# Two transformer layers with routed experts on one core: the first attention steps of layer two and six of eight final additions moved in among granule turns

## The chip, the cores and the metric

The kernel runs on one core of one Trainium2 chip. A core has five engines that run their own instruction streams and meet only at semaphores: PE (TensorE, matrix products; its weight loads are listed apart as PEld), DVE (VectorE), ACT (ScalarE), POOL (GpSimd) and SP (SyncE, which here only issues DMAs). The metric is the device time of one execution in microseconds. Before the change it is 1631.62 us, the median of three runs (1628.56 to 1633.24).

## The reference

The input is 32 sequences of 256 tokens with 128 features. There are two layers; each adds a causal attention and then a feed-forward part with 8 experts, of which every token uses two.

```python
x = L0_attn_encodings                                   # (32, 256, 128)
x = x + _L0_attn_ref(_layernorm(x), ...)                # 16 heads of 8
x = x + _L0_ffn_ref(_layernorm(x), ...)                 # top 2 of 8 experts, relu, biases
x = x + _L1_attn_ref(_layernorm(x), ...)
x = x + _L1_ffn_ref(_layernorm(x), ...)                 # top 2 of 8 experts, silu(x@w0) * (x@w1)
```

The two picks of each token are weighted with a softmax. All of it is float32; precision is kept by splitting operands into a high and a low half (`xt_hi`, `xt_lo`).

## The kernel before

`X` holds all tokens in SBUF for the whole program. Each layer has two stages.

The attention stage is a software pipeline over 32 batches (one sequence each). One step of it has 12 slots; in a step every engine works on several batches of different age. `at(k)` is the batch k steps back. In layer two the batch of a step is taken one step later, and the step before it adds the expert results of layer one to `X`: POOL does this in slot 7 (L624, two additions from `y_back`, which SP loads from `back_dram` at L418). Then a batch goes through its statistics on DVE (slot 0), the reciprocal root on POOL (L559, L564, slot 0), the normalisation on ACT (L699, slot 1), a transposition on PE (slot 3), the query and key projections on PE (L952, slot 5), and their high and low halves on ACT (L739) and DVE (L1234). SP then copies the halves into the stacked layouts `kz` and `q_stack` with 15 DMAs per batch (L437, L401). The scores of that batch (L859, L861 on PE, the maximum at L1183 on DVE) start in slot 6 of the following step.

Near the end of attention, the tokens are sorted by expert: rows go to `rows_dram` and are read back in granules of 256 rows that belong to one expert. The feed-forward stage is a pipeline over 72 granules. In turn t granule t is transposed (L1056), granule t-1 is split (ACT L776, DVE L1425), granule t-2 is multiplied with the up weights (L1026 in layer one, L1024 in layer two), granule t-3 is transposed again (L1035), granule t-4 goes through the down weights (L1047), and granule t-5 is scaled on ACT (L786, into `y_row`) and scattered by POOL to `back_dram` with two indirect DMAs (L647). `y_row` has three buffers, so ACT waits in each turn until the granule three turns older has landed in `back_dram`. Layer one has an addition of the down bias on DVE (L1421) between L1047 and L786. In layer two DVE copies (L1429) and multiplies by the gate half (L1436).

`EARLY = 26` batches are routed first; their granules come before all others, so at most 59 granules hold them. The first 17 turns are already laid among the last attention steps by the table `TURN_AT`. Turns 72 to 76 only drain the pipeline. When the 72 granules of layer one are done, SP loads the weights of layer two (L384, L387, 1 MB each) and then waits for all scatters before it loads `y_back` for batch 0.

After layer two's granules SP waits for all scatters, then loads the expert results in eight parts of 1 MB (L494, two DMAs each) into three buffers in `probs`; DVE adds them to `X` (L1446, L1448), and SP stores each part of 512 KB (L497):

```python
for i in range(BATCHES // 4):
    if i >= RING:
        sp.wait_ge(last_ok, i - RING + 1)
    for s in range(PICKS):
        sp.dma_start(back4[i % RING][:, s, :, :], back_view[s][...]).then_inc(last_in[i % RING], 16)
for b in range(0, BATCHES, 4):
    sp.wait_ge(last_ok, b // 4 + 1)
    sp.dma_start(out_view[...], X[...]).then_inc(stored, 16)
```

The order of everything is written out by hand; no scheduler is involved. Turns that are not in the table stand in a loop of 12 turns.

Of the kernel before, what the change touches and what calls it, by code (L numbers as in the profile page):

```python
# [17 lines left out]
ALU = mybir.AluOpType  # L18
# [8 lines left out]
P = 128  # L27
# [36 lines left out]
FILL_AT = 19  # L64

# [17 lines left out]
def pipeline(eng, count, deepest, slots, work, also=None, unroll=RING, done=0, static=0):  # L83

    first = max(deepest, static)
    while (count - first) % unroll:
        first += 1
# [3 lines left out]
    with eng.Fori(0, (count - first) // unroll) as loop:  # L93
# [3 lines left out]
    for i in range(count, count + deepest):  # L97
# [6 lines left out]
def run(eng, count, blocks, last):  # L104
# [3 lines left out]
    for layer, (attention, prepare, table, feed_forward) in enumerate(blocks):  # L108
# [19 lines left out]
        pipeline(eng, count, 8 + layer, ATTN_SLOTS, after_combine if layer else shifted, with_attention)  # L128
        pipeline(eng, GRANULES, 8, 1, feed_forward, unroll=UNROLL, done=len(turns), static=LAST_STATIC + 1)
    last()  # L130


def build(nc, w, x_dram, out_dram):
    BATCHES = x_dram.shape[0]
    with ExitStack() as ctx:
# [101 lines left out]
        back4 = [p_flat[:, a:a + 2048].rearrange("p (s t d) -> p s t d", s=PICKS, d=D) for a in (0, 2048, 4096)]  # L237
# [15 lines left out]
 
        def up_flat(k, part):

            return ((q_flat, s_flat), (k_flat, z_flat))[k][part]
# [41 lines left out]
        last_in = [sem(f"last_in{r}") for r in range(RING)]  # L298
# [72 lines left out]
        def _(sp):  # L371
# [26 lines left out]

            def sp_queries(b, part):
# [4 lines left out]
            for layer in range(2):  # L404
                base = layer * BATCHES

                def step(at, slot):
                    b = at(0)
                    if layer and b.exists:
                        if b.least == 0:  # L410
                            for r in range(RING):
# [9 lines left out]
                    if b.exists:  # L421
# [4 lines left out]

                        for part in (0, 1, 2):
# [52 lines left out]
                if layer == 0:  # L480

                    sp.wait_ge(F["raw_ok"], GRANULES)
                    load_up(raw_up, w["up"][1][0], up_in)
                    sp.wait_ge(F["y_ps"], GRANULES)
                    load_down(1)
            for r in range(RING):
                sp.wait_ge(written[r], 2 * 32 * (GRANULES // RING))
            sp.wait_ge(F["y_ps"], 2 * GRANULES)
            sp.wait_ge(F["y_ok"], 2 * GRANULES)
            for i in range(BATCHES // 4):  # L490
                if i >= RING:
                    sp.wait_ge(last_ok, i - RING + 1)
                for s in range(PICKS):
                    sp.dma_start(back4[i % RING][:, s, :, :], back_view[s][:, i * 4 * TILES:(i + 1) * 4 * TILES, :]).then_inc(last_in[i % RING], 16)  # L494
# [998 lines left out]
```

## Time and profile before

| | |
|---|---|
| median of 3 runs | 1631.62 us |
| the profiled execution's own time | 1632.41 us |
| its span, first to last instruction | 1630.6 us |
| PE busy | 1481.8 us (91%) |
| DVE, ACT, POOL busy | 1217.5, 1067.4, 1144.6 us |
| PE in the chain that ended last | 70% |
| granted PE clock, mean | 0.956 |

The span is one execution on the one core. The time of the profiled execution lies 1.8 us above its span and 0.8 us above the median of the runs. PE's idle time is not spread evenly: the page shows the span in 40 slices of 40.8 us, and those slices in which PE is far from busy are the first, the twentieth or so (between the layers) and the last.

### The profile page before, as it was taken

The numbers are of one execution on the slowest core, as the hardware profiler recorded it, in microseconds if no ns is written. First come the engines' busy times: TensorE is split into PE (matmuls) and PEld (weight loads), VectorE is DVE, ScalarE is ACT, GpSimd is POOL, SyncE is SP. The second block draws the span as 40 slices with busy tenths as digits, with TensorE's granted clock in tenths as the row PEclk, the third lists the DMA queues.
The fourth block names the chain that finished last, engine by engine and source line by source line (L and its number), as shares of the span: only waits on it lengthen the run. The fifth ranks groups of instructions, "written<-read, shape, count | busy, mean of one in ns | idle before, by whom it ended". The sixth has DMA issues, their size and how long they took to land.

```text
span 1630.6 us, 47379 instructions
## 1 busy us (share of the span) xinstructions
PE 1481.8 (91%) x12808; PEld 1207.2 (74%) x12809; DVE 1217.5 (75%) x3770; ACT 1067.4 (65%) x2440; POOL 1144.6 (70%) x1652
## 2 busy tenths in 40 slices
PE   4999999999999878999479999999999997999980
PEld 2788888888888668888347777777777765888870
DVE  4888888888888855555267888888888876655544
ACT  4677777777777746666237777777777865454540
POOL 5457777777777767777535788888888875766660
PEclk9999999999999979999679999999999997999995
DMA  3432222221212034332222232322222213333219
GB/s 81 124 108 64 68 60 68 59 70 57 71 57 71 23 95 124 105 98 83 74 78 71 76 93 75 88 78 85 83 79 85 73 37 99 116 95 90 86 41 309
DMA packets 128755, 138.49 MB, mean 85 GB/s; under 512 B 23614, under 2 KB 115660, under 8 KB 128656
## 3 DMA queue, kind: packets, MB, share of 16 engines
q1 hardware_dynamic: 111248, 103.43, 22.3%
q0 software_dynamic: 17408, 33.87, 6.4%
q8 instruction: 47, 0.77, 0.2%
q14 instruction: 52, 0.43, 0.1%
HBM read 46.58 MB, written 42.37 MB: 55 GB/s over the span
## 4 chain that ended last, share of the span: by engine, by line
PE 70%; DVE 7%; issue 6%; ACT 5%; SPq 4%; POOL 4%; DMA 3%; DVEq 0%; ACTq 0%; POOLq 0%
PE ps L888 10%; PE ps L902 9%; PE ps L861 8%; PE ps L1047 8%; PE ps L1024 6%; PE ps L859 6%; PE ps L1035 4%; SPq L437 3%; PE ps L1026 3%; DVE neg_max L1183 3%; PE ps L952 2%; PE ps L1056 2%; PE ps L936 2%; PE ps L913 2%; PE ps L924 2%
## 5 line engine op out<-in xcount | busy, mean ns | idle before, releaser
L692 ACT ACTIVATE probs<-ps 128x512 f32<-128x512 f32 x768 | 454.9, 604 | 139.2 <-PE ps L888 128.3
L1183 DVE TENSOR_REDUCE neg_max<-ps 128x4 f32<-128x512 f32 x768 | 505.1, 682 | 20.0 <-PE ps L861 16.3
L602 POOL TENSOR_SCALAR_AFFINE_SELECT probs<-probs 128x512 f32<-128x512 f32 x512 | 319.9, 639 | 152.1 <-ACT probs L692 145.8
L861 PE MATMUL ps<-kz,q_stack 96*128 96x512 f32 x768 | 421.8, 553 | 0.0
L888 PEld LDWEIGHTS ps<-q_stack,kz 128*128 128x128 f32 x2048 | 333.1, 191 | 55.0 <-ACT probs L692 11.6
L647 POOL DMA_INDIRECT back_dram<-probs x288 | 282.9, 982 | 122.5 <-issue 112.1
L888 PE MATMUL ps<-q_stack,kz 128*128 128x256 f32 (+1 forms) x2048 | 358.5, 278 | 3.1 <-ACT probs L692 1.6
L594 POOL DMA_INDIRECT rows_dram<-x_row,row_at x256 | 261.8, 1023 | 54.1 <-issue 46.7
L902 PE MATMUL ps<-probs,v_pad 128*32 128x256 f32 (+1 forms) x4096 | 220.8, 333 | 3.1 <-POOL probs L602 3.0
L859 PE MATMUL ps<-mask_b,ident_b 128*128 128x512 bf16 x512 | 201.2, 393 | 11.2 <-DMA kz<-halves 9.9
L1047 PE MATMUL ps<-w_down,probs 128*128 x1152 | 161.2, 284 | 13.6 <-ACT probs L786 12.1
L1047 PEld LDWEIGHTS ps<-w_down,probs 128*128 128x128 f32 x1152 | 141.8, 194 | 28.4 <-issue 27.3
L902 PEld LDWEIGHTS ps<-probs,v_pad 128*32 128x32 f32 x4096 | 107.2, 109 | 66.0 <-POOL probs L602 3.6
L861 PEld LDWEIGHTS ps<-kz,q_stack 96*128 96x128 f32 x768 | 152.8, 199 | 0.9 <-DVE neg_max L1183 0.3
L559 POOL TENSOR_TENSOR rstd<-var_eps,minus_half 128x4 f32<-128x4 f32 x74 | 76.8, 1038 | 67.2 <-DVE var_eps L1126 66.4
L776 ACT ACTIVATE xt_hi<-ps 128x256 fp32r<-128x256 f32 x144 | 55.4, 384 | 96.5 <-PE ps L1056 96.5
L1024 PE MATMUL ps<-kz,xt_hi 128*128 x288 | 110.0, 423 | 3.2 <-issue 1.5
L699 ACT ACTIVATE xn<-X,x_shift,rstd 128x128 f32 (+1 forms) x128 | 56.2, 486 | 77.6 <-POOL x_shift L564 77.4
L786 ACT ACTIVATE probs<-ps,probs 128x128 f32<-128x128 f32 x288 | 89.9, 366 | 20.2 <-DVE ps L1421 12.5
L1234 DVE SCALAR_TENSOR_TENSOR halves<-ps,b_qk,halves 128x256 fp32r<-128x256 f32 x128 | 56.1, 480 | 62.1 <-ACT halves L739 61.2
L1429 DVE COPY probs<-ps 128x512 f32<-128x512 f32 x72 | 49.8, 691 | 69.0 <-PE ps L1035 69.0
L1035 PE MATMUL ps<-ident,probs 128*128 128x128 f32 x576 | 88.1, 276 | 0.5 <-DVE probs L1436 0.5
(204 smaller groups left out, 2897.6 us busy)
## 6 DMA issues: line engine op xcount, KB each, us to landing
kz<-halves SPq DMA_DIRECT2D x768, 32.0 KB
q_stack<-halves SPq DMA_DIRECT2D x192, 128.0 KB
probs<-rows_dram SPq DMA_DIRECT2D x144, 130.0 KB
y_back<-back_dram SPq DMA_DIRECT2D x64, 128.0 KB
probs<-back_dram SPq DMA_DIRECT2D x16, 512.0 KB, 5.3
back_dram<-probs POOLq DMA_INDIRECT x288
rows_dram<-x_row,row_at POOLq DMA_INDIRECT x256
out<-X SPq DMA_DIRECT2D x8, 512.0 KB, 6.1
```

The source lines that it names most:

```text
L594: nc.gpsimd.indirect_dma_start(out=rows_dram, out_offset=bass.IndirectOffsetOnAxis(ap=row_at[:, b.ring, s, t:t + 1], axis=0), in_=x_row[:, ...
L602: nc.gpsimd.affine_select(out=view, in_=view, compare_op=ALU.is_ge, fill=0.0, base=0, pattern=[[0, SLOTS], [1, P]], channel_multiplier=-1) ...
L647: nc.gpsimd.indirect_dma_start(out=back_dram, out_offset=bass.IndirectOffsetOnAxis(ap=xs[:, b.six, t, D + 1:D + 2].bitcast(U32), axis=0), ...
L692: nc.scalar.activation(dst, ps[:, BT[u % 2], :].rearrange("p (c q) -> p c q", q=SEQ if kind < 2 else P), ACT.Exp, scale=SCALE)\
L859: nc.tensor.matmul(bank.rearrange("p (c k) -> p c k", c=SLOTS), ident_b[:, :], mask_b[:, :].unsqueeze(1).broadcast_to([P, SLOTS, P]), star ...
L861: nc.tensor.matmul(bank, q_stack[0:96, b.ring, g, qt * P:(qt + 1) * P], kz[0:96, b.ring, g * SLOTS:(g + 1) * SLOTS, kt * P:(kt + 1) * P], ...
L888: ins = nc.tensor.matmul(ps[:, BT[u % 2], j * n:(j + 1) * n], kz[:, b.ring, g * SLOTS + c, kt * P:(kt + 1) * P], q_stack[:, b.ring, g, kt ...
L902: ins = nc.tensor.matmul(ps[32 * c:32 * c + 32, BO, col + kt * P:col + SEQ], v_pad[:, b3.ring, kt, lo:lo + 32], probs[:, g, c, 0:SEQ] if k ...
L1024: ins = nc.tensor.matmul(ps[:, BW[b2.pair][t], :], rows, both_ups(part)[:, bass.ds(off, 2 * HID)], start=(j == 0), stop=(j == 2), skip_gro ...
L1035: ins = nc.tensor.transpose(ps[:, BHS[layer], ch * SEQ + t * P:ch * SEQ + (t + 1) * P], h_rows[:, b3.pair, t * HID + ch * P:t * HID + (ch ...
L1047: ins = nc.tensor.matmul(ps[:, BY[layer], t * D:(t + 1) * D], h_t[:, b4.pair, ch * SEQ + t * P:ch * SEQ + (t + 1) * P], d_flat[:, bass.ds( ...
L1183: nc.vector.tensor_reduce(neg_max[:, b.ring, (0, 1, 1)[kind], (0, 0, 1)[kind], g * SLOTS:(g + 1) * SLOTS], ps[:, BS[u % 3], :].rearrange(" ...
```

## The change

Two things move. First, the last nine turns of layer one's granules (68 to 76) no longer stand before layer two's attention but inside its steps 0 and 1, and the steps' operations for batch 0 and the addition for batch 1 stand between them. For that the transposed granule halves move from `xt_hi`, `xt_lo` to two free buffers of `halves`, the up weights of layer one to another part of `q_stack`, and SP's weight loads for layer two to step 3. Second, six of the eight final parts are loaded as soon as 59 granules of layer two are written, added by DVE after turns 69, 70, 72, 74, 75 and 76, and stored from there; the buffers for them are in `kz`, `q_stack` and `halves`. To place either by hand, the loop of turns stops at turn 60 in place of 72.

```diff
+STOP = 60
+ADD_AT = {69: 0, 70: 1, 72: 2, 74: 3, 75: 4, 76: 5}
+EARLY_DONE = (EARLY * 512 + 8 * 255) // GRANULE
+RAMP_AT = {(0, 8): 68, (0, 9): 69, (0, 10): 70, (0, 11): 71, (1, 1): 72, ...}
...
-        pipeline(eng, count, 8 + layer, ATTN_SLOTS, after_combine if layer else shifted, with_attention)
-        pipeline(eng, GRANULES, 8, 1, feed_forward, unroll=UNROLL, done=len(turns), static=LAST_STATIC + 1)
-    last()
+        def with_experts(i, slot):
+            if layer and i in ADD_AT:
+                last(ADD_AT[i])
+        def with_last_experts(i, slot):
+            if (i, slot) in RAMP_AT:
+                blocks[0][3](lambda back: Batch(RAMP_AT[(i, slot)] - back, None, GRANULES, UNROLL), 0)
+        pipeline(eng, count, 8 + layer, ATTN_SLOTS, ..., with_attention, begin=with_last_experts if layer else None)
+        pipeline(eng, GRANULES, 8, 1, feed_forward, with_experts, unroll=UNROLL, ..., stop=STOP, until=None if layer else min(RAMP_AT.values()))
+    for part in range(len(ADD_AT), count // 4):
+        last(part)
...
+            def early_rows_written(layer):
+                for r in range(RING):
+                    sp.wait_ge(written[r], 32 * ((GRANULES // RING) * layer + (EARLY_DONE - r + RING - 1) // RING))
...
                         if b.least == 0:
+                            early_rows_written(0)
+                        if b.least == RING:
+                            sp.wait_ge(F["raw_ok"], GRANULES)
+                            load_up(raw_up, w["up"][1][0], up_in)
+                            sp.wait_ge(F["y_ps"], GRANULES)
+                            load_down(1)
                             for r in range(RING):
                                 sp.wait_ge(written[r], 32 * (GRANULES // RING))
...
+            early_rows_written(1)
+            for i in range(4):
+                load_results(i)
+            for i in range(len(ADD_AT)):
+                store_rows(i)
+                if i + 4 < len(ADD_AT):
+                    load_results(i + 4)
             for r in range(RING):
                 sp.wait_ge(written[r], 2 * 32 * (GRANULES // RING))
+            for i in range(len(ADD_AT), BATCHES // 4):
+                load_results(i)
+            for i in range(len(ADD_AT), BATCHES // 4):
+                store_rows(i)
```

On POOL, between the layers, the program had the last scatters (two a turn) in a row, then batch 0's addition from `y_back`, the root and shift, the bias addition, and batch 1's addition.

```order
L647 DMA back_dram<-probs 16384x128 x10
L624 TENSOR_TENSOR X<-X,y_back 128x256 x2
L559 TENSOR_TENSOR rstd<-var_eps,minus_half 128x4
L564 TENSOR_SCALAR x_shift<-mv,rstd 128x1 x2
L636 TENSOR_TENSOR X<-X,b_out 128x256
L624 TENSOR_TENSOR X<-X,y_back 128x256 x2
L559 TENSOR_TENSOR rstd<-var_eps,minus_half 128x4
```

The same place of POOL's program in the changed kernel, where the lines have moved by 41 (L688 was L647, L665 was L624, L600 was L559, L605 was L564, L677 was L636):

```order
L688 DMA back_dram<-probs 16384x128 x16
L665 TENSOR_TENSOR X<-X,y_back 128x256 x2
L688 DMA back_dram<-probs 16384x128 x8
L600 TENSOR_TENSOR rstd<-var_eps,minus_half 128x4
L605 TENSOR_SCALAR x_shift<-mv,rstd 128x1 x2
L688 DMA back_dram<-probs 16384x128 x2
L677 TENSOR_TENSOR X<-X,b_out 128x256
L688 DMA back_dram<-probs 16384x128 x4
L665 TENSOR_TENSOR X<-X,y_back 128x256 x2
L688 DMA back_dram<-probs 16384x128 x4
L600 TENSOR_TENSOR rstd<-var_eps,minus_half 128x4
```

Batch 0's addition now stands ahead of 18 scatters, its root and shift ahead of 10, and batch 1's addition ahead of 4.

On DVE, at the end of the program, the last turns had the split (L1425), the copy (L1429) and the product (L1436), and all sixteen additions to `X` came after them; the first four stand here.

```order
L1425 TENSOR_TENSOR xt_lo<-ps,xt_hi 128x256
L1429 COPY probs<-ps 128x512
L1436 TENSOR_TENSOR probs<-probs,ps 128x512
L1429 COPY probs<-ps 128x512
L1436 TENSOR_TENSOR probs<-probs,ps 128x512
L1429 COPY probs<-ps 128x512
L1446 TENSOR_TENSOR X<-X,probs 128x1024
L1448 TENSOR_TENSOR X<-X,probs 128x1024
L1446 TENSOR_TENSOR X<-X,probs 128x1024
L1448 TENSOR_TENSOR X<-X,probs 128x1024
```

In the changed kernel the same three operations have the lines L1473, L1477 and L1484, and the additions L1493 and L1495. These rows are the end of turn 69 to the start of turn 72 on DVE:

```order
L1484 TENSOR_TENSOR probs<-probs,ps 128x512
L1493 TENSOR_TENSOR X<-X,kz 128x1024
L1495 TENSOR_TENSOR X<-X,kz 128x1024
L1473 TENSOR_TENSOR halves<-ps,halves 128x256
L1477 COPY probs<-ps 128x512
L1484 TENSOR_TENSOR probs<-probs,ps 128x512
L1493 TENSOR_TENSOR X<-X,kz 128x1024
L1495 TENSOR_TENSOR X<-X,kz 128x1024
L1473 TENSOR_TENSOR halves<-ps,halves 128x256
L1477 COPY probs<-ps 128x512
L1484 TENSOR_TENSOR probs<-probs,ps 128x512
L1473 TENSOR_TENSOR halves<-ps,halves 128x256
```

Two parts of two additions each now stand ahead of the splits of turns 70 and 71; a third stands behind turn 72, and the other three behind the last copy.

## Rows read from the trace of the kernel before

**Rows 1.** The page: busy tenths of 40 slices of the span.

```profile
PE   4999999999999878999479999999999997999980
```

**Rows 2.** Stretches: PE, PEld, DVE, ACT, POOL busy, PE clock, DMA share, GB/s.

```profile
780.00:800.00 20.00, 9.00 (x62) 7.72 (x60) 4.17 (x10) 6.14 (x18) 12.77 (x13) 0.75 0.38 111
800.00:820.00 20.00, 4.32 (x16) 3.29 (x16) 3.01 (x13) 3.31 (x9) 7.29 (x12) 0.50 0.14 43
...
1600.00:1610.00 10.00, 0.00 (x0) 0.00 (x0) 8.42 (x7) 0.00 (x0) 0.00 (x0) 0.50 1.01 382
```

**Rows 3.** Chain of waits between the layers: start, duration, what.

```profile
789.83 2.01 PE ps L1047 x8
...
795.72 6.00 DMA back_dram<-probs
...
811.98 1.66 PE ps L952 x6
```

**Rows 4.** Timeline between the layers: start, duration, engine, line, idle before.

```profile
774.50 0.98 POOL L647 DMA_INDIRECT back_dram<-probs  x1 [0.35 <-issue]
...
777.71 0.98 POOL L647 DMA_INDIRECT back_dram<-probs  x1 [2.23 <-issue]
...
793.03 0.84 SPq L387 DMA_DIRECT2D w_down<-down  x1
...
801.90 5.29 SPq L418 DMA_DIRECT2D y_back<-back_dram  x4
804.67 0.72 POOL L624 TENSOR_TENSOR X<-X,y_back 128x256 f32<-128x256 f32 x1 [7.96 <-DMA y_back<-back_dram]
...
813.72 0.84 ACT L739 ACTIVATE halves<-ps,b_qk 128x256 fp32r<-128x256 f32 x2 [2.26 <-PE ps L952]
...
816.54 1.02 POOL L559 TENSOR_TENSOR rstd<-var_eps,minus_half 128x4 f32<-128x4 f32 x1 [3.74 <-DVE var_eps L1126]
...
822.42 0.41 PE L952 MATMUL ps<-xt_hi,w_lo 128*128 128x256 f32 x1
...
827.07 0.61 PE L859 MATMUL ps<-mask_b,ident_b 128*128 128x512 bf16 x1 [4.23 <-DMA kz<-halves]
```

**Rows 5.** The same timeline, at the scores of batches 1 and 2.

```profile
839.13 0.65 PE L859 MATMUL ps<-mask_b,ident_b 128*128 128x512 bf16 x1
...
852.91 0.39 PE L859 MATMUL ps<-mask_b,ident_b 128*128 128x512 bf16 x1 [0.19 <-DMA kz<-halves]
```

**Rows 6.** Timeline of layer two's last turns, PE, DVE, ACT and POOL.

```profile
1556.36 0.97 POOL L647 DMA_INDIRECT back_dram<-probs  x1 [0.30 <-issue]
...
1560.23 0.33 SPq L468 DMA_DIRECT2D probs<-rows_dram  x1
...
1567.12 0.97 POOL L647 DMA_INDIRECT back_dram<-probs  x1 [2.23 <-issue]
...
1570.48 0.68 DVE L1436 TENSOR_TENSOR probs<-probs,ps 128x512 f32<-128x512 f32 x1
...
1570.70 0.48 PE L1024 MATMUL ps<-kz,xt_hi 128*128 x1
...
1573.64 0.48 PE L1024 MATMUL ps<-kz,xt_hi 128*128 x1
...
1582.75 0.66 PE L1035 MATMUL ps<-ident,probs 128*128 128x128 f32 x4 [0.48 <-DVE probs L1436]
...
1590.20 0.98 POOL L647 DMA_INDIRECT back_dram<-probs  x1 [0.30 <-issue]
```

**Rows 7.** The end of the program: DMA issues and additions.

```profile
1592.45 19.71 SPq L494 DMA_DIRECT2D probs<-back_dram  x16
...
1597.35 1.23 DVE L1446 TENSOR_TENSOR X<-X,probs 128x1024 f32<-128x1024 f32 x1 [13.21 <-DMA probs<-back_dram]
...
1599.91 1.23 DVE L1446 TENSOR_TENSOR X<-X,probs 128x1024 f32<-128x1024 f32 x1
```

**Rows 8.** Landing times of the final stores, from their line's view.

```profile
DMA to landing us min/median/max: 5.3/6.1/9.3
```

More of the change, by code:

```diff
@@ L80, in __init__, with pipeline @@
         self.sixth = self.least // UNROLL if loop is None else loop + least // UNROLL
-def pipeline(eng, count, deepest, slots, work, also=None, unroll=RING, done=0, static=0):
+def pipeline(eng, count, deepest, slots, work, also=None, unroll=RING, done=0, static=0, stop=None, until=None, begin=None):
+    stop = stop or count
     first = max(deepest, static)
-    while (count - first) % unroll:
+    while (stop - first) % unroll:
         first += 1
@@ L92, in pipeline @@
             work(lambda back, i=i: Batch(i - back, None, count, unroll), slot)
-    with eng.Fori(0, (count - first) // unroll) as loop:
+            if begin:
+                begin(i, slot)
+    with eng.Fori(0, (stop - first) // unroll) as loop:
         for u in range(unroll):
@@ L96, in pipeline @@
                 work(lambda back, u=u: Batch(first + u - back, loop, count, unroll), slot)
-    for i in range(count, count + deepest):
+    for i in range(stop, until or count + deepest):
         for slot in range(slots):
@@ L251, in build, with turned_hi, turned_lo @@
         back_view = [back_dram[s * TOKENS:(s + 1) * TOKENS, :].rearrange("(p n) d -> p n d", p=P) for s in range(PICKS)]
+        def turned_hi(b):
+            return halves[:, RING - 1, b.pair, :]
+        def turned_lo(b):
+            return halves[:, RING - 1, 2 + b.pair, :]
         def up_flat(k, part):
-            return ((q_flat, s_flat), (k_flat, z_flat))[k][part]
+            return (q_flat[:, SEQ * GROUPS:], s_flat)[part]
         def wide_ups(b, k):
@@ L425, in step @@
                             sp.wait_ge(kz_zero, b.least + 1)
+                        if layer and b.least == 1:
+                            sp.wait_ge(F["up_ps"], GRANULES)
                         for part in (0, 1, 2):
@@ L657, in parts @@
                 return attention, lambda k, e: None, table, feed_forward
-            run(pool, BATCHES, [parts(0), parts(1)], lambda: None)
+            run(pool, BATCHES, [parts(0), parts(1)], lambda part: None)
         @block.scalar
@@ L685, in attention @@
                         g, kind = u // 3, u % 3
+                        if layer and b.least == 0 and u == 0:
+                            for r in range(RING):
+                                act.wait_ge(written[r], 32 * (GRANULES // RING))
                         after(act, S["st_ps"], b, UNITS, u + 1, base)
@@ L817, in parts @@
                 return attention, prepare, lambda step, slot: None, feed_forward
-            run(act, BATCHES, [parts(0), parts(1)], lambda: None)
+            run(act, BATCHES, [parts(0), parts(1)], lambda part: None)
         @block.tensor
@@ L848, in attention @@
                             stacks_done(pe, b, layer)
+                            if layer and b.least == 0:
+                                pe.wait_ge(F["y_ok"], GRANULES)
                         if u >= 3:
@@ L1020, in feed_forward @@
                         for t in range(TILES):
[L1021 to L1022 removed]
+                            for j, (a, part) in enumerate(((turned_hi(b2), 0), (turned_lo(b2), 0), (turned_hi(b2), 1))):
+                                rows = a[:, t * P:(t + 1) * P]
                                 if layer:
@@ L1058, in parts @@
                 return attention, lambda k, e: None, lambda step, slot: None, feed_forward
-            run(pe, BATCHES, [parts(0), parts(1)], lambda: None)
+            run(pe, BATCHES, [parts(0), parts(1)], lambda part: None)
         @block.vector
```

53 lines of the change are left out of this document (23 added, 30 removed).

## Prediction, made before the changed kernel was run

> **What bounds the kernel now.** I read the page first. PE is at 90% or more of nearly every slice, except the first, those around the twentieth and the last [rows 1]. Either the work of the other slices shrinks, which this change does not attempt, or those holes close. The busy time by stretch then gives their depth: between 780 and 800 us PE works 9.00 of 20 us, between 800 and 820 only 4.32, at a granted clock of 0.50, which is 1.2 GHz. At the end, between 1600 and 1610, PE does nothing and the DMA engines are full at 382 GB/s [rows 2]. The chain of waits names what fills the hole between the layers: PE's last product of layer one at 789.83, the last scatter, issued at 795.72, which takes 6.00 us to land [rows 3], and then in the timeline the load of `y_back`, the addition at 804.67, and batch 0's way through the projections and SP's stacking, until its first scores start at 827.07 [rows 4]. From the timeline of the last turns and of the end I take what layer two's tail waits for [rows 6, 7].
>
> **The hole between the layers.** The reader should follow three instants: first scores of batches 0, 1 and 2, now at 827.07, 839.13 and 852.91 [rows 4, 5].
>
> The early rows are written well before turn 68, and batch 0's `y_back` needs no more. POOL meets its addition behind the scatters of granule 62, which end near 771.5 (the first scatter of granule 64 is at 774.50 and two pairs lie ahead of it). The addition is 2 x 0.72 plus gaps, 1.8 us, so it ends near 773.4. Eight scatters follow (granules 63 to 66). From 777.71 to 795.72 there are 14 intervals, 1.286 us each, and one gap of 2.23 us where 0.30 is usual: 8 x 1.286 + 1.93 gives 785.7 [rows 3, 4]. Then the root, 1.02, and the shift, 1.8 together: 787.6. ACT must normalise batch 0 (0.9 us) ahead of its part of turn 72, so granule 67 is scaled at 789.7 and PE's down product of granule 68, which waits for that, comes at 789.8; it was at about 781.8, three turns of some 2.6 before the last one at 789.83 and a little [rows 3]. So PE loses 8 us here first.
>
> After that PE has more to do between its waits (steps under 1 us are taken from the same timeline). Product of 68 to 790.9, transposition of batch 0 and its two halves to 792.6, bias and scaling to 793.8, product of 69 to 795.0, projections (six products, 1.66 us at the half clock [rows 3]) to 796.8, ACT's high halves to 797.7. SP needs 12.5 us from there to the first scores (814.56, where ACT ends at 813.72 + 0.84, to 827.07 [rows 4]): stacked at 810.2. DVE's low halves hold the bias of 69 back to 799.0, so products of 70 and 71 come at 799.8 and 802.2. POOL: granule 69 from 799.8, batch 1's addition 1.8, granules 70 and 71, together 9.5 us: batch 1's root at 809.4. From that root to the end of batch 1's projections is 6.3 us (816.54 to 822.83 [rows 4]), and PE's program has batch 0's scores behind them: 815.7, a gain of 11.4. Batch 1's scores come 12.5 us after its high halves at 816.7: 829.2, a gain of 9.9. Batch 2 keeps its 13.8 us distance [rows 5]: also 9.9.
>
> SP's two weight loads move from the wait between the layers, where their 2 MB lay beside the last scatters, into step 3, ahead of `y_back` of batch 3 and the stacking of batch 2. The issue of the second takes 0.84 us [rows 4]; while both are in flight a transfer can take 6.00 us [rows 3]. SP is nearly without slack here, since batch 2's scores wait for its stacks [rows 5]. I take 1 us of loss, near the issue time, because the last stack DMA comes 10 us later. Gain of this part: 9. From below, if the loads delay a stack by the whole 6.0, it is 4; from above, if POOL's 2.23 gap does not fall here, 13.
>
> **The end.** The 59th granule's second scatter is issued at 1556.36, and SP's load of granule 71, which waits for it, goes out at 1560.23, so a scatter takes 3.9 us to land [rows 6]. SP then is free for four parts, 4 MB, at 382 GB/s 11 us: from 1560.6 to 1571.6. DVE's additions are two of 1.23, 2.5 us per part with the gap [rows 7]. The product of turn 69 ends at 1571.2, the part at 1573.7, the split of granule 69 (0.42) at 1574.1; PE wants it at 1573.64: 0.5 us late. A turn of PE is 2.94 us (1570.70 to 1573.64 [rows 6]) and DVE has about 1.8 of work in it, so the second part, right in the next turn, puts PE another 1.4 behind. The third lies behind turn 72 and holds the product for granule 71 until 1585.6, where PE took it at 1582.75: 2.8 us in all. The last copy ends at 1587.0, three parts take 7.5: 1594.5. The last scatter (1590.20 before [rows 6]) is late by 1.5 to 2.8 and no longer what ends last; SP stands at the store of part 5, ahead of the loads of parts 6 and 7.
>
> So these loads start at 1594.9 in place of 1592.45. To the first addition 4.9 us as now [rows 7], and 1.3 for the half megabyte of store ahead; the second part 2.6 later (1597.35 to 1599.91 [rows 7]): additions end at 1606.3. Store issue 0.4, landing 5.3, the least of the eight [rows 8]: 1612.0, against a span of 1630.6. Gain 18.6.
>
> Against it stands the bulk load beside the scatters. ACT's scaling needs the granule three turns older to have landed, and the scatter at 1567.12, behind another gap of 2.23, has only about 4.2 us for it. At the 6.00 us of rows 3 ACT is 1.9 late, most of which DVE's additions cover anyway. I take 1 us: gain 17.6. Bounds: 20 if DVE's delays vanish in PE's slack, 13 if landing times grow further with 4 MB in place of 2.
>
> What does a transfer cost beside a full queue? The row says 6.00 us where 3.9 is the ordinary case. The Trainium skill (DMA: Bandwidth & Descriptors, "Queues, rings and completion order") says that a DMA engine changes between queues after a packet of some 9 to 17 descriptors. By it a scatter would wait for about one packet of the bulk load, not for the whole of it, and the sum would stay as it is; a strict order of arrival would give the lower bound.
>
> Sum: 9 + 17.6 = 26.6, so 1632.4 - 26.6 = 1605.8 for the profiled kind of execution; the median of the runs lies 0.8 below, 1605. I say 1606, since the unpriced effects are rather losses. The double buffering of the granule halves costs nothing: the wait on the up product of the turn before last is over when the transposition that precedes it on PE is done. The turns 60 to 67 taken out of the loop are the same instructions.
>
> **Rivals.**
> First, the ramp does not shorten. For it speaks that POOL has no free time in turns of layer one (two scatters fill 2.57 us) and gets 6 us more, and that SP's stacking is the pace of the ramp. Against it: before, the same engines had 20 us of idle waiting here [rows 2]. Gain then 2: 1632.4 - 17.6 - 2 = 1613.
> Second, DVE's additions and POOL's scatters disturb each other. Twelve additions of 1.23 stand beside scatters of 0.97; if each pushed a scatter back by a full 0.97, POOL, which lags already, would be up to 8 us later at the end, and so would the last loads: 1614. No row has such a pair. The Trainium skill (SBUF — State Buffer, "SBUF: two separate sides") has it that a DVE operation with two inputs in SBUF and a GpSimd operation that reads SBUF exclude each other. By it, the time would be that 1614.
> Third, slower: the granted clock. With PE's waits of 6 to 8 us strewn over turns 69 to 76 it goes to 0.50 sooner, as it is between 800 and 820 [rows 2], and if it came back late, layer two's attention, in which PE is full, would run at 1.2 GHz. Each microsecond at half clock costs half a microsecond, so from 54 us more at 0.50 the gain is used up; at 80 the time is 1632.4 - 26.6 + 40 = 1646. Against it: the hole before was deeper and page slices behind it are at 9 [rows 1].
>
> **How the numbers follow.** Forecast 0.70 (its own range 1599 to 1611), first rival 0.15, second 0.11, third 0.02, the remaining 0.02 for no change that can be told. The parts' bounds give 4 + 13 = 17 and 13 + 20 = 33: 1615 to 1599. The range 1598 to 1616 takes the first two rivals in. About 0.3% is what a measurement of this kernel tells from nothing: faster 0.96, same 0.02, slower 0.02.
>
> **What would show it.** In the profile after: first scores of batch 0 near 816, and batch 2's ten us earlier than now; PE's hole of 35 us replaced by short ones; POOL's scatters back to back until 809; weight loads in flight at about 830 with POOL's addition of batch 3 waiting for them. At the end: PE's delays of 0.5 and 1.4 us after turns 69 and 70 released by DVE; parts 3 to 5 back to back on DVE from 1587 (less the first gain); four load DMAs and two stores behind them. Wrong would be: scatters that land after 10 us or more, DVE waiting for a part in turn 69, or stacks of batch 0 ready only after PE asks for them.

## The result, and the profile after

The changed kernel takes 1604.43 us (median of 4 runs, 1601.98 to 1607.43), the kernel before 1632.43 in the same comparison: a ratio of 0.9832, with a 95% interval of 0.9807 to 0.9857. The forecast was 1606, range 1598 to 1616. The profiled execution took 1601.98 us with a span of 1600.2; the mean granted clock rose from 0.956 to 0.965. It was the fastest of the four: against the profile of the kernel before (1632.41 us) it gains 30.4 us, where the medians differ by 28.0.

The page's row of PE, to be held against [rows 1]:

```profile
PE   3999999999999968999769999999999996999993
```

The last slice holds work again, and the hole between the layers is shallower. The stretches say by how much (columns as in [rows 2]):

```profile
780.00:800.00 20.00, 10.27 (x61) 9.13 (x59) 4.74 (x12) 7.14 (x20) 10.54 (x13) 0.83 0.07 20
800.00:820.00 20.00, 11.78 (x37) 7.91 (x38) 7.01 (x21) 3.09 (x10) 9.61 (x13) 0.50 0.21 56
...
1555.00:1560.00 5.00, 5.00 (x38) 4.61 (x37) 3.24 (x6) 2.48 (x6) 3.33 (x4) 1.00 1.01 402
```

In the 40 us between the layers PE is busy 22.05 us where it was 13.32. The third row is the other half of the change: the loads of the expert results run at 402 GB/s while PE is full, where they ran after PE had finished.

The timeline between the layers shows the ramp (start, duration, engine, line, idle before):

```profile
777.31 0.97 POOL L688 DMA_INDIRECT back_dram<-probs  x1 [0.80 <-issue]
...
783.43 1.07 POOL L600 TENSOR_TENSOR rstd<-var_eps,minus_half 128x4 f32<-128x4 f32 x1
...
785.26 0.88 ACT L743 ACTIVATE xn<-X,x_shift,rstd 128x128 f32<-128x128 f32 x2 [5.49 <-POOL x_shift L605]
...
787.16 2.07 PE L1095 MATMUL ps<-w_down,probs 128*128 x8 [5.44 <-ACT probs L832]
...
807.19 1.07 POOL L600 TENSOR_TENSOR rstd<-var_eps,minus_half 128x4 f32<-128x4 f32 x1
...
813.34 0.65 PE L907 MATMUL ps<-mask_b,ident_b 128*128 128x512 bf16 x1
...
826.66 0.61 PE L907 MATMUL ps<-mask_b,ident_b 128*128 128x512 bf16 x1 [0.49 <-DMA kz<-halves]
...
844.76 0.39 PE L907 MATMUL ps<-mask_b,ident_b 128*128 128x512 bf16 x1
...
860.54 0.39 PE L907 MATMUL ps<-mask_b,ident_b 128*128 128x512 bf16 x1 [0.79 <-DMA kz<-halves]
```

Read four distances from before. Batch 0's scores start at 813.34 instead of 827.07 [rows 4], 13.7 us earlier; batch 1's at 826.66 instead of 839.13 [rows 5], 12.5 earlier; batch 2's at 844.76 instead of 852.91 [rows 5], 8.2 earlier; batch 3's at 860.54, which before stood at 868.14, 7.6 earlier. So nearly 5 us are given back, 4.3 of them between batches 1 and 2. SP's queue and the chain show where. First SP's own issues:

```profile
825.02 0.44 SPq L408 DMA_DIRECT2D raw_up<-up  x1
825.67 0.82 SPq L411 DMA_DIRECT2D w_down<-down  x1
826.70 4.43 SPq L453 DMA_DIRECT2D y_back<-back_dram  x2
831.18 5.78 SPq L474 DMA_DIRECT2D kz<-halves  x8
```

Then the chain of waits in the same place:

```profile
830.71 4.52 DMA y_back<-back_dram
...
835.39 0.74 POOL X L665
...
838.35 1.03 POOL rstd L600
```

The two issues of `y_back` take SP 4.43 us behind the 2 MB of weights, 3.96 of it the first one, and the transfer another 4.52, and POOL's addition of batch 3 waits for it. Its root comes at 838.35, 7.8 us before the 846.14 of the kernel before, where batch 2's had come 13.2 before. SP begins to stack batch 2 only behind these issues, at 831.18.

In the last turns of layer two (timelines of POOL, PE and DVE):

```profile
1555.76 0.97 POOL L688 DMA_INDIRECT back_dram<-probs  x1 [2.23 <-issue]
...
1562.36 1.15 PE L1095 MATMUL ps<-w_down,probs 128*128 x8 [0.99 <-ACT probs L832]
...
1563.57 1.65 PE L1072 MATMUL ps<-kz,halves 128*128 x6
...
1573.74 0.68 DVE L1484 TENSOR_TENSOR probs<-probs,ps 128x512 f32<-128x512 f32 x1
...
1574.47 0.66 PE L1083 MATMUL ps<-ident,probs 128*128 128x128 f32 x4 [0.84 <-DVE probs L1484]
...
1576.13 1.15 PE L1095 MATMUL ps<-w_down,probs 128*128 x8 [1.00 <-DVE probs L1477]
...
1578.82 1.42 POOL L688 DMA_INDIRECT back_dram<-probs  x1 [0.90 <-ACT probs L832]
...
1583.10 0.98 POOL L688 DMA_INDIRECT back_dram<-probs  x1 [0.30 <-issue]
```

And the chain over the same stretch and the end:

```profile
1555.76 5.65 DMA back_dram<-probs
...
1564.27 7.26 DMA back_dram<-probs
...
1583.10 3.41 DMA back_dram<-probs
...
1587.93 6.07 DMA halves<-back_dram
```

Before, the chain had no landing here; now two scatters beside bulk transfers take 5.65 and 7.26 us to land, ACT's scaling waits for each, and DVE's product for granule 71 stands at 1573.74, behind two additions. PE takes it at 1574.47, which is 8.3 us before the 1582.75 of [rows 6]; 3.1 us of a lead of 11.4 are gone by then. The rest, 1.2 us up to the last scatter, goes behind it.

SP's queue shows the end. A row with a count runs from the first issue to the end of the last and takes in SP's waits between them: the four stores of the first row were issued in 0.37 to 0.39 us each, as DVE finished their parts.

```profile
1573.25 10.23 SPq L525 DMA_DIRECT2D out<-X  x4
1586.58 0.83 SPq L520 DMA_DIRECT2D q_stack<-back_dram  x2
1587.45 0.91 SPq L520 DMA_DIRECT2D halves<-back_dram  x2
1594.01 2.92 SPq L525 DMA_DIRECT2D out<-X  x2
```

The last scatter lands at 1586.51 and the loads go out behind it at 1586.58; DVE's last early addition had ended at 1583.08. Two parts remain to be loaded where there were eight [rows 7], and the view of the stores' line has

```profile
DMA to landing us min/median/max: 3.2/3.2/7.0
```

in place of [rows 8].

The whole account follows one instant after another (before less after). The attention of layer two runs 7.5 us earlier. Its end, where the first granules of layer two are fed in, adds 2.7 (scatter 145 of 288 at 1367.05 instead of 1377.24: 10.2). The granule turns drift by about 0.02 us each, 1.2 us over 62 turns, to 11.4. The last 18 scatters lose 4.3, so that the last is 7.1 earlier (1583.10 against 1590.20 [rows 6]). From there to the end it is 17.1 us instead of 40.4. 7.1 + 23.3 = 30.4, the difference of the two spans.

### The profile page after: what moved, and what is told of

It is laid out like the page before. It is cut to its first block, busy times and chain, and to the rows that moved or that the text cites. A ratio compares the mean times of both kernels' runs of the same rounds, so it can differ in the third digit from the quotient of the medians.

```text
span 1600.2 us, 47207 instructions
## 1 busy us (share of the span) xinstructions
PE 1484.1 (93%) x12808; PEld 1210.0 (76%) x12809; DVE 1215.7 (76%) x3770; ACT 1066.5 (67%) x2440; POOL 1144.5 (72%) x1652
## 4 chain that ended last, share of the span: by engine, by line
PE 55%; issue 13%; DVE 10%; POOL 9%; ACT 6%; SPq 4%; DMA 3%; DVEq 1%; POOLq 0%; ACTq 0%
PE ps L936 9%; PE ps L950 8%; PE ps L909 7%; POOL back_dram L688 6%; PE ps L907 5%; DVE neg_max L1231 4%; PE ps L1072 4%; PE ps L1095 4%; SPq L474 3%; PE ps L1000 2%; PE ps L1083 2%; PE ps L984 2%; PE ps L972 2%; PE ps L961 1%; PE ps L1013 1%
## 5 line engine op out<-in xcount | busy, mean ns | idle before, releaser
L688 POOL DMA_INDIRECT back_dram<-probs x288 | 283.7, 985 | 129.1 <-issue 107.3
L600 POOL TENSOR_TENSOR rstd<-var_eps,minus_half 128x4 f32<-128x4 f32 x74 | 76.9, 1039 | 66.9 <-DVE var_eps L1174 66.2
L1072 PE MATMUL ps<-kz,halves 128*128 x432 | 118.9, 411 | 3.3 <-issue 1.8
L822 ACT ACTIVATE halves<-ps 128x256 fp32r<-128x256 f32 x144 | 55.3, 384 | 96.4 <-PE ps L1104 96.4
L832 ACT ACTIVATE probs<-ps,probs 128x128 f32<-128x128 f32 x288 | 89.9, 366 | 26.2 <-DVE ps L1469 13.8
L1477 DVE COPY probs<-ps 128x512 f32<-128x512 f32 x72 | 49.8, 691 | 63.4 <-PE ps L1083 63.4
L1072 PEld LDWEIGHTS ps<-kz,halves 128*128 128x128 f32 x432 | 76.5, 190 | 17.9 <-issue 5.1
```

The lines of the kernel that those rows point to most:

```text
L688: nc.gpsimd.indirect_dma_start(out=back_dram, out_offset=bass.IndirectOffsetOnAxis(ap=xs[:, b.six, t, D + 1:D + 2].bitcast(U32), axis=0), ...
L832: ins = nc.scalar.activation(y_row[:, b5.ring, t, :], ps[:, BY[layer], t * D:(t + 1) * D], ACT.Copy, scale=xs[:, b5.six, t, D:D + 1])
L1072: ins = nc.tensor.matmul(ps[:, BW[b2.pair][t], :], rows, both_ups(part)[:, bass.ds(off, 2 * HID)], start=(j == 0), stop=(j == 2), skip_gro ...
```

## The experiments

All edits are to the changed kernel; ratios are to the kernel before, runs of the same chip. In the edits `...` stands for lines that are not shown.

### The two halves apart

`ramp_only`: no additions and no loads in the last turns.

```diff
-ADD_AT = {69: 0, 70: 1, 72: 2, 74: 3, 75: 4, 76: 5}
+ADD_AT = {}
...
-            early_rows_written(1)
-            for i in range(4):
-                load_results(i)
...
+            for i in range(BATCHES // 4):
+                if i >= 4:
+                    sp.wait_ge(last_ok, i - 3)
                 load_results(i)
```

All eight parts are loaded behind the last scatter, as in the kernel before, but into four buffers where that has three.

> Only the first half of the change: nine turns of layer one among steps 0 and 1 of layer two's attention, the eight final parts all after the last scatter (with four buffers in place of three). Theory (the two halves add up, the first is worth about 7.5 us and the second about 19 to 20): 7 to 9 us faster than before, near 1624. Rival (the halves are not independent, an earlier end of layer one's granules also shortens what follows): more than 10 us faster, and the end only part then worth less than 18.

`end_only`: layer two's attention begins after layer one's turns, SP waits for all of layer one's scatters before batch 0, and loads the weights there again.

```diff
-begin=with_last_experts if layer else None
+begin=None
-until=None if layer else min(RAMP_AT.values())
+until=None
...
-                            early_rows_written(0)
+                            for r in range(RING):
+                                sp.wait_ge(written[r], 32 * (GRANULES // RING))
...
+                if layer == 0:
...
+                    load_up(raw_up, w["up"][1][0], up_in)
...
+                    load_down(1)
```

> Only the second half: six of eight final parts early, layer one's turns 68 to 76 all before layer two's attention and the weights loaded there as before. Theory: 19 to 20 us faster than before, near 1613. Rival: as above, less than 18 us.

Measured: 1620.6 us, ratio 0.9927 [0.9908, 0.9946], and 1611.6, ratio 0.9885 [0.9859, 0.9911]. The product of the two ratios is 0.9813, inside the interval of the whole change, though near its edge: the times agree with halves that add up, the ramp's kernel about 12 us by its ratio (10.4 by its medians) and the end's about 19. The 7 to 9 us expected of `ramp_only` were too few. By instants its last scatter is 9.2 us ahead, and from there to the end it takes 38.3 us instead of 40.4. No early addition stands there; what differs is the fourth buffer, so 2.1 us are more likely that buffer's than the ramp's. In `ramp_only` the last 18 scatters lose nothing (9.13 us ahead at their start, 9.17 at the last). The loss in the last turns therefore belongs to the end's half; in `end_only` it is 4.5.

### Where the ramp loses: the weight loads

`weights_late`: both loads, with their waits, go behind the stacking of the last batch.

```diff
-if b.least == RING:                    # ahead of y_back of batch 3
+if layer and b.least == BATCHES - 1:   # behind the last stacks
     load_up(raw_up, w["up"][1][0], up_in)
     load_down(1)
```

> The changed kernel with SP's two weight loads (2 MB) behind the stacking of batch 31 in place of in front of batch 3's load in step 3. Theory (these loads cost the ramp 5 us: batch 1's scores are 12.5 us earlier than before and batch 3's only 7.6): about 5 us faster than the changed kernel, near 1599, POOL's addition of batch 3 without its wait. Rival (the ramp falls back to the pace of POOL or of SP's stacking in any case): within 1 us of the changed kernel.

Measured: 1600.56 us, ratio 0.9807 [0.979, 0.9824]; the profiled execution, the fastest of the four, has a span of 1594.9. The interval overlaps that of the change (0.9807 to 0.9857), so times alone do not settle it; instants do. SP's rows, POOL's next root and the scores of batch 2, from its timeline:

```profile
824.58 0.81 SPq L449 DMA_DIRECT2D y_back<-back_dram  x2
...
826.53 5.68 SPq L470 DMA_DIRECT2D kz<-halves  x8
...
832.50 1.02 POOL L601 TENSOR_TENSOR rstd<-var_eps,minus_half 128x4 f32<-128x4 f32 x1
...
839.11 0.39 PE L908 MATMUL ps<-mask_b,ident_b 128*128 128x512 bf16 x1
```

The two issues take 0.81 us instead of 4.43, batch 2's stacking starts at 826.53 instead of 831.18, its scores come at 839.11 instead of 844.76, batch 3's root comes at 832.50 instead of 838.35, and the attention runs 11.9 us ahead of before instead of 7.5. So the loads cost 5.7 to 5.9 us at these two instants and 4.4 us at the end of attention, where I had put 1. Six profiles have the ramp of the changed kernel (its own, `ramp_only`, `adds_late`, `no_early_loads`, `two_ahead` and `adds_68`). In them batch 3's root is 7.3 to 8.0 us ahead of before; with the late weights it is 13.6.

### Which turn is placed where

`turn71_later` gives turn 71 to the next step, `turn72_first` puts turn 72 ahead of batch 0's normalisation on ACT.

```diff
-RAMP_AT = {... (0, 11): 71, (1, 1): 72, ...}
+RAMP_AT = {... (1, 0): 71, (1, 1): 72, ...}     # turn71_later
+RAMP_AT = {... (0, 11): 71, (1, 0): 72, ...}    # turn72_first
```

> The changed kernel with turn 71 behind slot 0 of step 1 in place of slot 11 of step 0, so that POOL computes batch 0's root ahead of granule 66's scatters. Theory (ACT's 5.5 us wait for the shift, and with it PE's 5.4 us wait, follow from the root's place behind those scatters): the wait falls by 2.6 us and first scores come 2 to 3 us earlier; of that 1 to 2 us are left at the end, near 1602.5. Rival (the scatters are the limit up to turn 76, so what the root gains they lose): first scores within 0.5 us of the changed kernel's.

> The changed kernel with turn 72 behind slot 0 of step 1 in place of slot 1, so that ACT scales granule 67 before it waits for batch 0's shift. Theory (PE's 5.4 us wait at the down product of granule 68 comes from ACT's waiting for the shift first): this wait goes, batch 0's projections come at about the same time, granules 68 to 71 some 3 us earlier, and with them POOL's last scatter and batch 1's root: 2 to 3 us at first scores, 1601 to 1602. Rival (batch 0's own chain and its stacks take the limit over): under 1 us at first scores.

Measured: 1601.67, ratio 0.9822 [0.9798, 0.9846], and 1602.63, ratio 0.9827 [0.9806, 0.9847]. By times alone neither can be told from the change. By instants both gain: batch 0's scores come at 810.28 and 810.26, 3.1 us earlier than in the changed kernel, a little more than expected. Batch 3's root in `turn71_later` is

```profile
835.41 1.02 POOL L600 TENSOR_TENSOR rstd<-var_eps,minus_half 128x4 f32<-128x4 f32 x1
```

In `turn72_first` it stands at 835.47. Both are 10.7 us ahead of before, where the six profiles with the unchanged ramp have 7.3 to 8.0. At the end of attention 8.7 and 8.8 us are left, 1.2 and 1.3 more than in the changed kernel; that difference is smaller than the one between the six profiles there (4.1 to 7.5). For the second kernel, ACT's row in the timeline is

```profile
785.31 0.88 ACT L743 ACTIVATE xn<-X,x_shift,rstd 128x128 f32<-128x128 f32 x2 [2.45 <-POOL x_shift L605]
```

ACT did turn 72's part in what was a wait of 5.49 us.

### What makes the last turns late

`adds_late` keeps the early loads and makes all six additions after turn 76.

```diff
-if layer and i in ADD_AT:
-    last(ADD_AT[i])
+if layer and i == max(ADD_AT):
+    for part in range(len(ADD_AT)):
+        last(part)
```

> The changed kernel with the early loads as they are, but all six early additions on DVE behind turn 76. It isolates what the loads alone do to the turns. Up to turn 67 the changed kernel's scatters are 11.4 us earlier than before, the last one only 7.1: 4.3 us are lost in the turns in between. Theory (scatters land 5.7 to 7.3 us after their issue behind the bulk loads, and ACT's scaling, three turns on, waits for that): most of it, 3 to 4.3 us, is still lost here with no addition among the turns. Rival (DVE's additions hold PE, as the prediction had it, 2.8 us of it): less than 1.5 us is lost. The end itself comes later under both, by 4 to 8 us, since DVE has 15 us of additions behind its last copy.

`no_early_loads` keeps the additions and has none of their loads, so it adds whatever lies in the buffers, and its result lacks the expert results of six parts.

```diff
-for i in range(4):
-    load_results(i)
 for i in range(len(ADD_AT)):
     store_rows(i)
-    if i + 4 < len(ADD_AT):
-        load_results(i + 4)
...
-dve.wait_ge(last_in[i % 4], 32 * (i // 4 + 1))
+if i >= len(ADD_AT):
+    dve.wait_ge(last_in[i % 4], 32)
```

> The changed kernel without the twelve load DMAs of parts 0 to 5: DVE's additions stand where they did and take whatever is in their buffers, so the expert results of these parts are not added. It isolates what the additions alone do to the turns. Theory (landing times are the loss): under 2 us lost between turn 67 and the last scatter. Rival (the additions are): 3 us or more lost. If both are needed, each alone costs less than 4.3 and together they cost less than the sum.

`adds_late`: 1610.34 us (2 runs), ratio 0.9867 [0.9845, 0.9888]; the last turns lose 2.4. `no_early_loads`: 1607.31 (2 runs), ratio 0.9848 [0.9827, 0.9869]; they lose 4.3, as much as with the loads. The first has landing times and no delay of PE by DVE. Its chain has

```profile
1556.53 5.82 DMA back_dram<-probs
```

and its POOL timeline has ACT's wait passed on, and a stretched scatter, the last but one, beside the additions behind turn 76:

```profile
1563.93 0.98 POOL L689 DMA_INDIRECT back_dram<-probs  x1 [1.31 <-ACT probs L833]
...
1579.78 1.95 POOL L689 DMA_INDIRECT back_dram<-probs  x1 [0.30 <-issue]
```

The second has no slow landing in its chain and DVE in front of PE; from its list of waits:

```profile
PEld ps L1079 <- DVE probs L1480: 1.4, 1, 1.4
```

The stretched scatter takes 1.95 us instead of 0.98, so 1.0 of the 2.4 us is the additions' doing even here: just before it the scatters had lost 1.4, and PE's down products lose no more than 1.4. So the theory that landing times are the loss falls. The additions alone make the whole of it, 4.3; the landings alone make 1.4, within the less than 1.5 of the rival; and together they do not add.

`two_ahead` keeps only two parts in flight, `adds_68` moves the first addition one turn earlier, so that the first two are no longer in neighbouring turns.

```diff
-for i in range(4):                      # two_ahead
+for i in range(2):
...
-    if i + 4 < len(ADD_AT):
-        load_results(i + 4)
+    if i + 2 < len(ADD_AT):
+        load_results(i + 2)
...
-ADD_AT = {69: 0, 70: 1, 72: 2, ...}     # adds_68
+ADD_AT = {68: 0, 70: 1, 72: 2, ...}
```

> The changed kernel with two parts loaded ahead in place of four, each further one behind the store of the part before. Theory: a scatter then meets 2 MB in place of 4 MB; landing times at or under 6 us, 1 to 2.5 us of the 4.3 come back, the time falls by 1 to 2 us. Rival (DVE now waits for its parts in turns 72 and 74, since a load goes out only after the part before is added): the same time or up to 2 us more.

> The changed kernel with the first two early additions after turns 68 and 70 in place of 69 and 70, so that each has a turn of its own behind it. Theory (the additions alone are the 4.3 us that the turns lose, and it is two in neighbouring turns that DVE cannot make up: 2.5 us of additions against about 1.15 us of slack in a turn): the loss between turn 67 and the last scatter falls to 2 to 3 us, the time by 1 to 2 us. Rival (landing times behind the bulk loads step in, as they cost 2.4 us without any addition): the loss stays above 3.5 us.

`two_ahead`: 1606.12, ratio 0.9844 [0.9823, 0.9866]; the last turns lose 3.9, and from the last scatter to the end it takes 20.6 us instead of 17.1. DVE's timeline:

```profile
1582.05 1.22 DVE L1493 TENSOR_TENSOR X<-X,kz 128x1024 f32<-128x1024 f32 x1 [2.05 <-DMA kz<-back_dram]
...
1586.90 1.23 DVE L1493 TENSOR_TENSOR X<-X,kz 128x1024 f32<-128x1024 f32 x1 [2.37 <-DMA kz<-back_dram]
```

SP's queue behind it:

```profile
1584.56 5.25 SPq L525 DMA_DIRECT2D out<-X  x2
1589.92 1.70 SPq L520 DMA_DIRECT2D q_stack<-back_dram  x2
```

Now DVE waits for parts 4 and 5, the store of part 5 waits for DVE, and the last loads stand behind it: the order that the prediction had forecast for the changed kernel. `adds_68`: 1605.67, ratio 0.9827 [0.9811, 0.9844]; the last turns lose 4.7, so two neighbouring parts are not the cause either; 2 to 3 had been expected.

### The best of it together

`ramp_best` has the late weights, turn 72 as in `turn72_first`, and turn 76 at the next step's start; `all_best` adds `adds_68` to it; `third_later` has the same ramp and the additions as below.

```diff
-RAMP_AT = {... (1, 1): 72, ... (1, 9): 76}             # all three
+RAMP_AT = {... (1, 0): 72, ... (2, 0): 76}
...
-ADD_AT = {69: 0, 70: 1, 72: 2, 74: 3, 75: 4, 76: 5}
+ADD_AT = {68: 0, 70: 1, 74: 2, 75: 3, 76: 4, 77: 5}   # third_later
```

> The changed kernel with the weight loads behind batch 31's stacks, turn 72 behind slot 0 of step 1, and turn 76 behind slot 0 of step 2, so that POOL computes batch 1's root ahead of granule 71's scatters. Theory: the 4.3 us of the weight loads, 1.2 us of turn 72 and up to 2.6 us of the root add up: batch 6's root 6 to 8 us earlier than in the changed kernel, the time near 1597. Rival (with the root earlier SP's stacking, 12.5 us a batch, is the pace): no more than the 4.3 + 1.2 us.

> The two kernels beside it in one. Theory: their gains add, near 1595 to 1597, some 8 us under the changed kernel. Rival: the end's gain is lost in the granted clock's phase and only the ramp's is seen: 1598 to 1600.

> The ramp with late weights, turn 72 behind slot 0 of step 1 and turn 76 behind slot 0 of step 2, and the early additions after turns 68, 70, 74, 75, 76 and 77: none behind turn 72, where the third one stood ahead of the product of granule 71 on DVE. Theory (not the neighbouring pair but this third part is what the last two down products wait for, since no later turn is left to make it up): the loss between turn 67 and the last scatter falls from 4.3 to 4.7 us to 1 to 2.5, and the time lies 1 to 3 us under the kernel with the same ramp and the third part behind turn 72 (1592.8), near 1591. Rival (four parts behind the last copy take 10 us, DVE ends later than the last scatter lands and SP's last store of them holds the last loads): no faster than that kernel.

`ramp_best`: 1592.83 us (1590.35 to 1597.6), ratio 0.9759 [0.9738, 0.9779]; `all_best`: 1595.11, 0.9772 [0.9759, 0.9785]; `third_later`: 1594.25, 0.9762 [0.9749, 0.9775]. The three can't be told from each other, and their ratios lie below that of the change, with intervals apart from its own. Two rows of `ramp_best`'s timeline:

```profile
800.70 1.06 POOL L601 TENSOR_TENSOR rstd<-var_eps,minus_half 128x4 f32<-128x4 f32 x1
...
806.85 0.65 PE L908 MATMUL ps<-mask_b,ident_b 128*128 128x512 bf16 x1
```

Batch 1's root and batch 0's scores come 6.5 us earlier than in the changed kernel, and the attention runs 17.2 us ahead of before. That is more than the sum that was expected: batch 6's root is 10.0 us earlier than in the changed kernel, for 6 to 8. `all_best` came out at the 1595 that was expected of it, but not by the sum named for it, since `adds_68` gave nothing at the end. The last turns lose 4.4, 4.7 and 3.9. `third_later` was meant to bring that loss down; half a microsecond is not that. In its chain the last scatter again stands late (`DMA back_dram<-probs` at 1575.35, landing in 3.54), with a scatter of 1.96 us just ahead of it. Up to that scatter 2.9 us were lost, where `ramp_best` had lost 4.4. Which part of DVE's delay, the landings and the stretched scatters makes up the 4 us that are left in every one of these kernels stays open; with the additions moved behind turn 76 it is 2.4 (1.4 ahead of the stretched scatter), with the additions and the loads gone from the turns it is nothing (`ramp_only`).

## Why the prediction was right, and where its terms were not

The sum was 26.6 us; the medians differ by 28.0 and the profiled executions by 30.4. The mechanism was the one forecast in both halves. That the time came so near the forecast is in part luck: one term was too small by 3 to 5 us, the first scores came 2.3 us earlier than worked out, a gain that was not in the sum was 2.7, and at the end two errors cancel.

**Weight loads: the term of 1 us was 4.4.** I had priced what the loads do to a stack DMA. What they did was to hold the issue of `y_back` for 4.43 us and its landing for 4.52, and the stacking of batch 2 stood behind the issue. "Batch 2 keeps its 13.8 us distance" was the step that failed: 18.1 was measured, and 13.0 in `weights_late`. The 6.0 of the lower bound was the better row: the bound of 4 for this half, the value taken 9, and 7.5 measured, though only because the scores came earlier than forecast. And 7.5 is the best of the six profiles with this ramp; the others have 6.9, 6.8, 5.8, 4.7 and 4.1. The upper bound of 13 is not what its condition gives, either: 9.9 and 1.9 are 11.8.

**First scores: 13.7 us for 11.4.** The chain was right (batch 1's root to the scores 6.15 us, forecast 6.3), but POOL's gap of 2.23 us did not fall here: the row at 777.31 has 0.80. The gap is tied to the program, not to chance: it stands ahead of scatter 270 of 288 in all fourteen kernels, and ahead of scatter 130 only in the two (the kernel before and `end_only`) that run turns 68 to 76 before layer two's attention. Batch 1's root came 2.2 us earlier than worked out. The upper bound had named this case. PE's first wait, forecast at about 8 us, is 5.44.

**A gain that was not in the sum: 2.7 us at the end of attention.** It goes with the granted clock; no run sets the clock alone. The stretch from 1360 to 1370 us in the kernel before (columns as in [rows 2], the clock is third from the end):

```profile
1360.00:1370.00 10.00, 7.34 (x20) 5.09 (x20) 4.80 (x25) 3.88 (x8) 5.88 (x8) 0.50 0.29 85
```

The same stretch in `ramp_only`:

```profile
1360.00:1370.00 10.00, 10.00 (x52) 8.64 (x52) 5.74 (x23) 6.28 (x12) 3.58 (x5) 0.68 0.09 28
```

And in the changed kernel:

```profile
1360.00:1370.00 10.00, 9.29 (x66) 7.81 (x64) 7.69 (x29) 7.08 (x15) 5.90 (x8) 1.00 0.12 38
```

The order of the work here is the same in all three, and `ramp_only` and the changed kernel stand within 1 us of each other in it. In the changed kernel the clock is back at 2.4 GHz throughout this stretch; `ramp_only`, with the same ramp, has 0.68 and gained 0.8 us here in place of 2.7. Over all variants this gain lies between 0.8 and 3.9 us, and `end_only`, which has no ramp, has 3.9. So it does not belong to the ramp.

**The last turns: 4.3 us for 2.8.** The delays were forecast at 0.5 and 1.4 us after turns 69 and 70 and 2.8 in all at the product for granule 71, with 1 more for the landings. Measured by PE against the lead of 11.4, 1.3 us are lost at 1563.57 (the instruction that stood at 1573.64), 0.9 more in the next turn, and 3.1 in all at 1574.47. The wait ahead of the first is not released by DVE, as had been forecast, but by ACT behind the scatter of 5.65 us (the row at 1562.36); in `no_early_loads` PE loses 1.2 in the same turn, and there it waits for DVE's split. Behind the product for granule 71 another 1.2 us go, which had no term. The scatter behind the gap of 2.23 us, put at 6.00, is this one. The one of 7.26 us, three turns on, had no term. That landings and additions would overlap was said ("most of which DVE's additions cover anyway"), and the two experiments bear it out.

**The end: 19.0 us for 17.6, by two errors that cancel.** Granting the 11.4 us, the last loads would start at 1598.0 in the time of before, forecast 1594.9. The prediction had it that the last scatter is "no longer what ends last" and that SP stands at the store of part 5. The additions did end where it had them, at 1583.08, which is 1594.5 in the time of before; but the last scatter landed 3.4 us later, at 1586.51, and the last loads wait for that. From there to the end it takes 13.6 us, forecast 17.1: no store lies ahead of the loads, since the last of the four had landed at 1586.33 (1.3 us had been put for it), and the last store lands in 3.2 us, not 5.3, with only one other in flight.

**The rivals.** The first (no shorter ramp, 1613) is refuted by `ramp_only`. The third, the clock that does not come back, fails: from 840 to 890 us it is at 1.00 in the changed kernel, and in every variant from 850 to 890. The second is real and small. In the twelve kernels with additions in the last turns, 134 scatters lie beside one; 29 of them take 1.19 to 1.96 us instead of 0.98 and four more 1.10 to 1.14, and of those beside none in these turns not one does. In the changed kernel it is two (1.38 and 1.42), 0.8 us in all, where the rival had 8. The Trainium skill (SBUF — State Buffer, "SBUF: two separate sides") would have a DVE operation with two inputs in SBUF and a GpSimd operation that reads SBUF exclude each other for a whole instruction. The largest stretch, 0.98 us, is below the 1.23 us of one addition and so fits such a wait, but three in four pairs show nothing: as a price per pair the rule does not hold here.

**Landing beside a bulk load.** A scatter took 5.65 us beside the first 4 MB of parts and another 7.26 us, when these had landed, beside two later parts (2 MB) and two stores; it was 3.9 and 3.41 otherwise. The Trainium skill (DMA: Bandwidth & Descriptors, "Queues, rings and completion order") lets a DMA engine change between queues after each packet. The first landing fits that a scatter is not held for the whole bulk load: issued behind all eight loads of the 4 MB, it landed at 1561.41, before the last two of them (1562.30 and 1563.65; the whole took 14.5 us from the first issue). The second tells nothing on the order, since the loads issued ahead of it landed first. Neither fits that a bulk load costs next to nothing.

## What to carry to other kernels

Work moved out of a tail and beside full engines is worth nearly the idle time that it leaves, less what it puts in front of the critical engines there; count a few microseconds for it. Here it was 4.3 of them in front of the last scatter, and no other placing of the additions among the turns brought it under 3.9. A bulk load put into SP's queue delayed the next small DMA of that queue twice, at issue and at landing, and with the issue all that SP had to do behind it: place it behind the last small one that someone waits for. For steps of a ramp follow instants (roots, first scores) and not times, and take the first instant behind the edit: at batch 3's root a step of 2.9 us stood clear of a spread of 0.7 between profiles of the same ramp, and at the end of attention that spread was 3.4.

## What the runs showed of the hardware

- An issue on SP can block: two small DMAs took 4.43 us to issue behind 2 MB in the queue (3.96 of it the first), 0.81 without. Of the eight stores of the kernel before, issued right behind its loads and each other, one took 4.76 us to issue and four more 1.63 to 1.74; in the changed kernel all eight took 0.37 to 0.41.
- The same program can keep or lose 2 us in the ramp, and the loss goes with when the granted clock comes back. Between 840 and 850 us it was 1.00 in the changed kernel and 0.70 and 0.72 in `no_early_loads` and `two_ahead`, which do the same work in the same order up to there. Batch 3's root is 7.7 and 8.0 us ahead of before in them, as in the changed kernel (7.8), batch 4's only 5.6 and 5.9 (7.8 there). By the end of attention they are 4.1 and 4.7 ahead, against 7.5; the further loss has no such row.

```profile
840.00:850.00 10.00, 9.75 (x64) 7.59 (x67) 5.32 (x14) 6.15 (x14) 4.22 (x8) 0.70 0.15 42
```

  That is the row of `no_early_loads`. Differences of 2 to 3 us between two profiles of this kernel, read at the end of attention, prove nothing.
- All variants run layer two's granule turns about 0.02 us per turn faster than the kernel before. No run tells why.
